# Expert feed-forward in 512-row tiles, after six and then two graphs

**Profiler page.** One profiled execution on the slowest core, in us unless ns is written; L12 is line 12 of the kernel. 1 busy time (PEld: TensorE's weight loads), 2 busy tenths in 40 slices (PEclk: granted clock), 3 DMA queues, 4 the chain that ended last, 5 costly groups with the idle time before them and its releaser, 6 DMA issues.

```text
span 1003.4 us, 25950 instructions
## 1 busy us (share of the span) xinstructions
PE 871.5 (87%) x7464; PEld 739.1 (74%) x7464; DVE 664.6 (66%) x2449; ACT 547.7 (55%) x1272; POOL 483.0 (48%) x710
## 2 busy tenths in 40 slices
PE   1989989999899976777777767988988899999998
PEld 1778767777678765555455547988988799999997
DVE  7567787877877667544444585776865476666663
ACT  0746766766667744455455630333333676666664
POOL 3433787777676666900260037777771142222220
PEclk9999999999999978999999998998989999999999
DMA  9540641414242045455353219876866500101011
GB/s 369 217 169 1 258 169 52 195 47 175 103 165 70 27 129 164 127 146 149 106 140 96 81 56 326 253 223 200 248 198 189 147 2 3 44 2 43 2 44 43
DMA packets 72659, 129.89 MB, mean 129 GB/s; under 512 B 10184, under 2 KB 55496, under 8 KB 70475
## 3 DMA queue, kind: packets, MB, share of 16 engines
q1 hardware_dynamic: 64330, 111.44, 32.8%
q0 software_dynamic: 8192, 16.79, 5.8%
HBM read 103.03 MB, written 25.17 MB: 128 GB/s over the span
## 4 chain that ended last, share of the span: by engine, by line
PE 59%; DVE 12%; POOL 12%; issue 10%; ACT 2%; DVEq 2%; DMA 2%; SPq 0%; ACTq 0%; POOLq 0%
PE ps L1149 11%; PE ps L1412 10%; POOL work L895 10%; PE ps L1434 5%; PE ps L759 5%; PE ps L1422 4%; PE ps L1428 3%; PE ps L1137 3%; PE ps L1159 3%; PE ps L744 3%; DVE adjT L787 2%; PE ps L1020 2%; PE ps L1423 2%; PE ps L1132 2%; DVEq L789 1%
## 5 line engine op out<-in xcount | busy, mean ns | idle before, releaser
L520 POOL DMA_INDIRECT expert_rows<-work x128 | 131.6, 1028 | 42.0 <-issue 29.1
L895 POOL DMA_INDIRECT work<-expert_out,work x128 | 130.3, 1018 | 43.9 <-issue 37.2
L1412 PE MATMUL ps<-work,adjT 128*128 128x129 f32 x1024 | 131.8, 282 | 20.0 <-DVE work L1283 20.0
L1412 PEld LDWEIGHTS ps<-work,adjT 128*128 128x128 f32 x1024 | 122.8, 196 | 20.0 <-issue 20.0
L1020 PE MATMUL ps<-work,adjT 128*128 128x128 f32 x1024 | 133.7, 287 | 0.3 <-DVE work L968 0.3
L1020 PEld LDWEIGHTS ps<-work,adjT 128*128 128x128 f32 x1024 | 128.6, 204 | 0.6 <-DVE work L968 0.6
L1074 DVE TENSOR_TENSOR work<-adjT,ws 128x512 f32<-128x512 f32 x128 | 88.3, 692 | 60.3 <-PE ps L1149 59.4
L1149 PE MATMUL ps<-work 128*128 128x128 f32 x1024 | 126.0, 276 | 0.0
L771 ACT ACTIVATE adjT<-ps,eb 128x256 f32<-128x256 f32 x156 | 65.5, 471 | 100.8 <-PE ps L744 72.0
L1149 PEld LDWEIGHTS ps<-work 128*128 128x128 f32 x1024 | 120.4, 193 | 0.1
L759 PE MATMUL ps<-ew,adjT 128*128 x936 | 81.6, 228 | 35.6 <-DVE adjT L787 27.2
(11 more groups left out here) (191 smaller groups left out, 1824.0 us busy)
## 6 DMA issues: line engine op xcount, KB each, us to landing
adjT<-in_adjT SPq DMA_DIRECT2D x8, 4096.0 KB, 14.0
adjT<-in_adjT SPq DMA_DIRECT2D x64, 512.0 KB, 4.9
adjT<-expert_rows SPq DMA_DIRECT2D x78, 128.0 KB, 2.2
expert_out<-adjT SPq DMA_DIRECT2D x78, 128.0 KB, 2.2
adjT<-in_wr SPq DMA_DIRECT2D x16, 512.0 KB, 3.5
out<-x SPq DMA_DIRECT2D x4, 1024.0 KB, 3.8
x<-in_x SPq DMA_DIRECT2D x1, 3072.0 KB, 31.3
expert_rows<-work SPq DMA_DIRECT2D x18, 128.0 KB, 1.8
```

The source lines that it names most:

```text
L520: G.indirect_dma_start(xs_rows, bass.IndirectOffsetOnAxis(slot[:, ring, k, i:i + 1], 0), zhl[:, ring, i, :], None).then_inc(r_scat[phase(t ...
L895: G.indirect_dma_start(yg[:, par, i, k, :], None, y_rows[t.n // TP], bass.IndirectOffsetOnAxis(places[:, par, i, k:k + 1], 0)).then_inc(c_ ...
L1412: mm = M.matmul(ps[:, t.s % 2, 0:D + 1], adjT[:, p, i, m * P:(m + 1) * P], xn[:, p * TB + m, :], start=(m == 0), stop=(m == TB - 1))
```

**Starting point.**

- time, median of 3 runs: 1003.71 us (1001.25 to 1007.7)
- the profiled execution's own time: 1005.23 us
- its span in the profile: 1003.4 us
- busy: PE / DVE / ACT / POOL: 871.5 / 664.6 / 547.7 / 483.0 us
- first layer, L744, 468 matmuls of 256 columns: 70.9 us busy, 24.4 us idle before
- second layer, L759, 936 matmuls of 128 columns: 81.6 us busy, 35.6 us idle before
- gathers, L895, 128 indirect DMAs: 130.3 us busy, 43.9 us idle before
- chain that ended last: PE 59%, DVE 12%, POOL 12%, issue 10%

**Task.**

```python
# x: (8 graphs, 1024 nodes, 128); adj: (8, 1024, 1024)
x = x + _L0_gnn_ref(_layernorm(x), adj, ...)   # stage A: adj @ x, 512-wide MLP, RMS norm, SiLU
x = x + _L0_ffn_ref(_layernorm(x), ...)        # stage B: the experts, touched by the change
x = x + _L1_gnn_ref(_layernorm(x), adj, ...)   # stage C: x, s_in * and s_out * around adj @ x
x = x + _L1_ffn_ref(_layernorm(x), ...)        # stage D: routed layers 256 -> 256

def _L0_ffn_ref(x, gamma, beta, Wr, br, W1, b1, W2, b2):   # 8 experts, top 2, 128 -> 256 -> 128
    xn = layernorm(x) * gamma + beta
    top_vals, top_idx = jax.lax.top_k(xn @ Wr + br, 2)
    w = softmax(top_vals)
    for e in range(8):
        h = gelu(xn @ W1[e] + b1[e])
        y = y + (h @ W2[e] + b2[e]) * w_full[..., e, None]
```

**Modification.** The phases of stage B become six graphs and two in place of four and four, and a tile has 512 rows in place of 256. The most tiles that the phases can need are then 31 and 15, 46 in all (23,552 rows in place of 19,968). Loaded tiles have 4 buffers in place of 8 and outputs 3 in place of 4; the transposes have one PSUM bank in place of two. The second-layer weights of a tile's expert, until now read by TensorE at an address held in a register, are copied by a DMA queued on SyncE into one of three buffers at fixed addresses. Buffers of stages B and C move in the work space, and stage C waits for some more of stage B before it writes over it. The scaling by `s_in` and `s_out` stays where it was.

```diff
-TS = 256
+TS = 512
 PH = 2
-TP = T // PH
-NTP = (2 * B * N // PH + E * (TS - 1)) // TS
-NT = PH * NTP
-CAP = B * N // PH + TS
-PHASE_ROWS = E * CAP + TS
+TPS = (48, 16)
+T0S = (0, 48)
+NTS = tuple((2 * n * P + E * (TS - 1)) // TS for n in TPS)
+N0S = (0, NTS[0])
+NT = sum(NTS)
+CAPS = tuple(n * P + TS for n in TPS)
+ROWS = tuple(E * c + TS for c in CAPS)
+R0S = (0, ROWS[0])
...
-ZIN = 8
-YO = 4
+G0S = tuple(n // RT for n in T0S)
+ZIN = 4
+YO = 3
+W2R = 3
...
-        yo = wb([YO, TS // P, D])
+        wy = carver(XN_AT)
+        yo = wy([YO, TS // P, D])
+        w2t = wy([W2R, 2 * HB * D], F16)
 
         B_START = T + 11
         B_BEGUN = T + LAG_A - B_START
-        STORE_LAG = ZIN + 4
-        ADJ_EVERY = 4
+        W2_LAG = ZIN - 1
+        STORE_LAG = ZIN + 2
+        ADJ_EVERY = 3
...
-                    if j == NTP - 4:
+                    b, q = j % ZIN, tile_phase(j)
+                    if j == N0S[1] - 4:
                         route_end_sp(sp, 1)
                     if j == 0:
                         sp.wait_ge(s_agg, T - TB)
                         sp.wait_ge(s_dout, T - TB)
-                    if j % NTP == 0:
-                        sp.wait_ge(r_tab, q + 1)
-                        sp.wait_ge(r_padded[q], PADDED)
-                        for ring in range(RINGS):
-                            sp.wait_ge(r_scat[q][ring], SCATTERED)
+                    if j == N0S[q]:
+                        rows_ready(sp, q)
...
+                t = j - W2_LAG
+                if 0 <= t < NT:
+                    if t == 0:
+                        sp.wait_ge(s_aggt, T)
+                        sp.wait_ge(b_w2, 1)
+                    at_least(sp, b_y, t - (W2R - 1))
+                    e = sp.value_load(etab[0:1, t:t + 1], min_val=0, max_val=E - 1)
+                    sp.dma_start(w2t[:, t % W2R], ew2[:, bass.ds(e, 1), :].rearrange("p a b -> p (a b)")).then_inc(b_w2t[t % W2R], 16)
+                t = j - STORE_LAG
+                if t >= 0:
                     sp.wait_ge(b_out, t + 1)
-                    q, k = divmod(t, NTP)
+                    q = tile_phase(t)
+                    k = t - N0S[q]
...
-                at_least(pe, b_zt, t.n - 1)
-                tr = ps[:, t.n % 2].bitcast(F16)[:, 0:2 * TS].rearrange("p (h q) -> p h q", h=2)
+                at_least(pe, b_zt, t.n)
                 for s in range(TS // P):
                     for h in range(2):
-                        mm = M.transpose(tr[:, h, s * P:(s + 1) * P], zin[:, b, s, h * D:(h + 1) * D], ident16[:])
+                        mm = M.transpose(zT_ps[:, h, s * P:(s + 1) * P], zin[:, b, s, h * D:(h + 1) * D], ident16[:])
                 mm.then_inc(b_tr, 1)
             if t := tile(1):
                 e = pe.value_load(etab[0:1, t.n:t.n + 1], min_val=0, max_val=E - 1)
                 if t.n == 0:
                     pe.wait_ge(s_aggc, T)
+                if t.n == 1:
                     pe.wait_ge(s_u, T)
                 pe.wait_ge(b_zt, t.n + 1)
                 at_least(pe, b_f32, t.n - 1)
                 for c in range(HB):
                     for n, (a, w) in enumerate(((0, 0), (0, 1), (1, 0))):
-                        mm = M.matmul(ps[:, 2 + t.n % 2, c * TS:(c + 1) * TS],
+                        mm = M.matmul(ps[:, 1 + 2 * (t.n % 2) + c, 0:TS],
                                       ew1[:, bass.ds(e * 2 + w, 1), c * P:(c + 1) * P].rearrange("p a b -> p (a b)"),
                                       zTb[:, t.n % 2, a], start=(n == 0), stop=(n == 2))
                 mm.then_inc(b_h, 1)
             if t := tile(3):
-                e = pe.value_load(etab[0:1, t.n:t.n + 1], min_val=0, max_val=E - 1)
                 if t.n == 0:
                     pe.wait_ge(s_stc, T)
-                    pe.wait_ge(b_w2, 1)
+                if t.n == 1:
+                    pe.wait_ge(s_x, T)
+                pe.wait_ge(b_w2t[t.n % W2R], 16 * (t.n // W2R + 1))
                 pe.wait_ge(b_lo, t.n + 1)
                 at_least(pe, b_out, t.n - 1)
                 for s in range(TS // P):
                     for c in range(HB):
                         for n, (a, w) in enumerate(((0, 0), (0, 1), (1, 0))):
                             k = w * HB + c
-                            mm = M.matmul(ps[:, 4 + t.n % 2, s * D:(s + 1) * D], hhl[:, t.n % 3, a, c * TS + s * P:c * TS + (s + 1) * P],
-                                          ew2[:, bass.ds(e, 1), k * D:(k + 1) * D].rearrange("p a b -> p (a b)"),
+                            mm = M.matmul(ps[:, 5 + t.n % 2, s * D:(s + 1) * D], hhl[:, t.n % 3, a, c * TS + s * P:c * TS + (s + 1) * P],
+                                          w2t[:, t.n % W2R, k * D:(k + 1) * D],
                                           start=(c == 0 and n == 0), stop=(c == HB - 1 and n == 2))
                 mm.then_inc(b_y, 1)
...
-                V.tensor_copy(zTb[:, t.n % 2].rearrange("p h q -> p (h q)"), ps[:, t.n % 2].bitcast(F16)[:, 0:2 * TS]).then_inc(b_zt, 1)
+                V.tensor_copy(zTb[:, t.n % 2].rearrange("p h q -> p (h q)"), zT_ps.rearrange("p h q -> p (h q)")).then_inc(b_zt, 1)
...
         wc = carver()
-        yg = wc([2, TB, 2, D])
         xnC = wc([2, TB, D])
         xsC = wc([2, TB, D])
+        soft = wc([TB, D])
         qC = wc([2, D])
+        YG_AT = 5 * TB * D + 2 * D
+        wc = carver(YG_AT)
+        yg = wc([2, TB, 2, D])
+        gexp = wc([T])
...
-                    if t.n % TP == 0:
-                        pool.wait_ge(r_back, t.n // TP + 1)
-                        b_is_over(pool, t.n // TP)
+                    q = phase(t)
+                    if t.n == T0S[q]:
+                        pool.wait_ge(r_back, q + 1)
+                        b_is_over(pool, q)
...
+                        if t.g == 1:
+                            b_is_over(dve, 1)
...
                     pe.wait_ge(c_adj[1 - par], graph_loads(t) * (TB * 16))
+                    if t.n == 0:
+                        pe.wait_ge(b_zt, NT)
+                        pe.wait_ge(b_f32, NT)
```

More of the change, by code:

```diff
@@ L54 @@
 RINGS = UA // RT
-GP = TP // RT
-ZIN = 8
-YO = 4
+G0S = tuple(n // RT for n in T0S)
+ZIN = 4
+YO = 3
+W2R = 3
 UD = 16
@@ L166, in build @@
         back = sb("back", [P, T, 2], U32)
-        WORK = 11776
+        WORK = 12032
         work = sb("work", [P, WORK])
@@ L186, in carver @@
             return carve
-        xs_rows = nc.dram_tensor("expert_rows", [PH * PHASE_ROWS, 2 * D], F16, kind="Internal").ap()
-        y_rows = [nc.dram_tensor(f"expert_out{q}", [NTP * TS, D], F32, kind="Internal").ap() for q in range(PH)]
+        xs_rows = nc.dram_tensor("expert_rows", [sum(ROWS), 2 * D], F16, kind="Internal").ap()
+        y_rows = [nc.dram_tensor(f"expert_out{q}", [NTS[q] * TS, D], F32, kind="Internal").ap() for q in range(PH)]
         block = ctx.enter_context(nc.Block())
@@ L302, in build @@
         b_load = [sem(f"b_load{k}") for k in range(ZIN)]
+        b_w2t = [sem(f"b_w2t{k}") for k in range(W2R)]
         b_tr = sem("b_tr")
@@ L322, in build @@
         rows_f = carver()([4, H0 + 2 * D])[0:3]
+        XN_AT = (RINGS + 2) * RT * D
         xn = wa([UA, D + 1])
@@ L350, in build @@
         zrow = wa([TS // P, 2 * D], F16)
+        zT_ps = ps[:, 0].bitcast(F16)[:, 0:2 * TS].rearrange("p (h q) -> p h q", h=2)
         aggT_ps = ps[:, 2].bitcast(F16)[:, 0:2 * P].rearrange("p (h q) -> p h q", h=2)
@@ L372, in build @@
         pad = wt([PH, E], I32)
[L373 to L380, removed]
+        iota_t = wt([NTS[0]])
+        e_f = wt([NTS[0]])
+        b_f = wt([NTS[0]])
+        wh = wt([TPS[0], E])
+        back_f = wt([TPS[0], 2])
+        at_over = at_t[0]
+        hit2 = wt([TPS[0], 2, E])
+        at_t[0] = at_over
+        over = wt([NTS[0], E])
+        part = wt([NTS[0], E])
         CONST_ROWS = [(sel3[:], "c_sel3"), (rows_f[:, 0, :], "rows")]
@@ L422, in phase, with tile_phase @@
         def phase(t):
-            return t.n // TP
+            return 0 if t.n < T0S[1] else 1
+        def tile_phase(j):
+            return 0 if j < N0S[1] else 1
         def ring_free(eng, t):
[L428 to L431, removed]
+            before = group(t) - RINGS
+            if before >= 0:
+                q = 0 if before < G0S[1] else 1
+                eng.wait_ge(r_scat[q][t.s // RT], ((before - G0S[q]) // RINGS + 1) * (2 * RT * 16))
         def route_dve_stats(dve, tile):
@@ L589, in route_table_dve @@
             V = nc.vector
-            it = iota_t[0:1]
+            n, mine = NTS[q], slice(N0S[q], N0S[q] + NTS[q])
+            it, ef, bf = iota_t[0:1, 0:n], e_f[0:1, 0:n], b_f[0:1, 0:n]
+            ov, pt = over[0:1, 0:n], part[0:1, 0:n]
             if q == 0:
                 dve.wait_ge(r_iota, 16)
[L593 to L602, removed]
+            link(dve, V.tensor_tensor(ov, it.unsqueeze(2).to_broadcast([1, n, E]),
+                                      first_t[0:1, 1:E + 1].unsqueeze(1).to_broadcast([1, n, E]), ALU.is_ge))
+            V.tensor_reduce(ef, ov, AX_X, ALU.add)
```

(100 more changed lines are left out.)

2 lines of the change are left out of this document (removed).

**Estimate beforehand.** The prediction took stage B to be bound by TensorE's sequence, then stage C by GpSimd's gathers. It summed 1003.7 - 14 (stage B steps) + 3 (losses) to about 992.5 us, range 979 to 1005 us.

**After the run.** The edit saved 5.2% of the run time.

The changed kernel takes 949.73 us (945.22 to 956.25, 4 runs) against 1002.48 us for the kernel before beside it: a ratio of 0.9475, 95% interval 0.9398 to 0.9553. The medians are 52.8 us apart; the two profiled executions, from which all rows are taken, are 60.0 us apart (spans of 943.4 and 1003.4 us). Times are medians of fast executions; the kernel further down with only the second layer fixed also had one execution of 2031.11 us, which is left out and which nothing here explains.

The account below looks back on a forecast made before the run.

Parts of the forecast that it names:

- What bounds stage B: Stage B: TensorE's own sequence sets the step, not its columns; 3.02 us per 256-row tile, with bursts busy 2.23 us.
- The step of 4.6 us for a 512-row tile: Stage B: old step 2.95 us plus 1.65 us burst growth; 49 steps take 225 us in place of 239, 14 less.
- The addresses in registers: Stage B, second layer: weights at fixed addresses may take a few tenths from the gap ahead of L759.
- About 3 us for larger zero-row writes and fewer buffers: Stage B: larger zero-row writes, one transpose bank and a longer drain cost about 3 us.
- From there on: After the second graph's statistics (618.6 us): GpSimd's gathers pace stage C, 24.2 us a graph, unchanged; earlier savings reach the end.
- The new split in six graphs and two: Start of the gathers: fewer tiles before the first gathers change nothing, as these wait for the statistics anyway.

**Why the prediction was wrong.**

The forecast was 992.5 us, in a range of 979 to 1005 us; measured were 949.73 us. The direction was right, the size was not. The step that failed is the price of one 512-row tile, 4.6 us, which was the old tile's time with all its gaps plus the growth of its bursts; an undisturbed tile took 3.08 us, since the gaps did not carry over.

**The main cause.** Stage B, the experts, was bound by TensorE's own instruction stream: for each tile it loaded the expert's number from a table into a register twice and did address arithmetic on registers, and that took 2.9 us while the matmul columns of a 256-row tile need only 1.49 us. With the second layer reading its weights at a fixed address (those of expert 0 for every tile, so that the choice of the expert is left out), and tiles still of 256 rows, the kernel took 946.44 us, 54.8 us less than before: the whole gain. A tile of 512 rows has the same loads and arithmetic for twice the columns. With 512-row tiles and the register addresses kept, the kernel took 948.29 us. So the two parts of the change are two cures for one cost, and each alone is enough.

**The price of the parts.** A step is the time from one tile's second-layer burst to the next one's; medians are given. At 256 rows, taking out the second layer's address arithmetic but keeping its table load gave 973.02 us and a step of 2.36 us in place of 2.87; taking out the load as well gave 1.74 us. One load more than before gave 1040.00 us, 35 us slower, and 3.47 us a step. So a table load took about 0.6 us of the stream, and the arithmetic of the second layer 0.5 us.

**What bounds stage B: right.** The prediction said that TensorE's sequence and not its columns sets the step. It did not go on to ask what the sequence consists of. The label on the gap ahead of the second layer did not help. In the kernel before, in the waits of TensorE from 400 to 580 us (total us, times, longest; L744 is the first layer, L759 the second):

```profile
PE ps L759 <- DVE adjT L787: 24.0, 52, 0.7
PE ps L744 <- issue: 17.7, 58, 0.5
```

The first line names a VectorE instruction, L787, which splits the result of the first layer. But the second layer of a tile runs one step after the split of that tile, and the split that the label names is the next tile's:

```profile
440.46 0.68 DVE L787 TENSOR_TENSOR adjT<-adjT 128x512 f16<-128x512 f32 x1
443.34 0.68 DVE L787 TENSOR_TENSOR adjT<-adjT 128x512 f16<-128x512 f32 x1
```

The second layer's burst at 444.35 us needs the first of these, which ended 3.2 us before it; the second ended 0.3 us before it. In the kernel with 256-row tiles and the second layer's weights at a fixed address VectorE did the same work, and in the same stretch of time these two waits are nearly gone (L758 is the second layer there):

```profile
PE ps L744 <- DVE adjT L782: 17.2, 10, 7.4
...
PE ps L758 <- DVE adjT L786: 4.6, 3, 2.2
...
PE ps L744 <- issue: 0.6, 3, 0.2
```

The three that are left of the second layer stand near the end of the stage (511.6 to 538.1 us). The new line on top, of the first layer, comes from stalls; its longest is the one at the change of phase, told below. So in both lines of before the stream arrived late, after the semaphore had come.

**The step of 4.6 us for a 512-row tile: the term that failed.** The prediction took the step of 2.95 us with all its gaps and added the growth of the bursts, 1.65 us. The growth was only 0.3 us too high: the busy times of the three bursts went from 0.39 + 0.85 + 0.99 to 0.61 + 1.46 + 1.50 us, 1.34 us more. The other 1.2 us were the gaps, which went, and the ends of bursts, which overlap with the next one. Stream and columns overlap, and all runs fit a step that is the longer of the two and not their sum. The stream grows little with the tile (the step is at most 3.3 us with both loads), and the columns grow to 2.99 us. Measured were 3.08 us undisturbed and 3.77 us as a mean with all stalls. From the first transposes to the last second-layer burst are 183.7 us, where the sum had 225 us for 49 steps (46 tiles and a lag of 3) and 3 us more for losses: 44 us too much, as much as the forecast was off (43 us). Two errors partly cancel in it: with 3.08 us for a step the sum would have had 151 us, 33 us too little for the stalls.

**The addresses in registers: noticed, but not seen as the cause.** The prediction gave the fixed addresses "a few tenths" of a step and left them out of the sum. For 512-row tiles that was rather too much: with the weights copied to fixed addresses the undisturbed step is 3.08 us, with register addresses 3.18. But with 256-row tiles the second layer's load and arithmetic took 1.1 us of each step, and it is this that a larger tile hides.

**About 3 us for larger zero-row writes and fewer buffers: too small, and the size of the writes was not it.** At the change of phase, where the tiles of the first graphs end, SyncE issues nine writes of zero rows between two loads of tiles, and eight of them took 8.4 us, as they did before with half the bytes (8.3 us). The next load waits behind them: the step there took 13.8 us, 10.7 us above 3.08. Before, these writes caused no gap. But more buffers for loaded tiles would not have been enough: the kernel with 256-row tiles, eight such buffers and a fixed address has a step of 9.75 us at the same place, as VectorE waits 7.83 us for a store queued behind the writes. A short step lays the stall bare. In all, the 45 steps of the changed kernel take 169.9 us, 31 us above 45 x 3.08.

**From there on: right.** The gathers of GpSimd pace the graphs as before (23.9 us for one, 24.2 before), and the 58.5 us won by the statistics of the second graph came through to the end. The new split in six graphs and two was taken to be neutral; with four and four the kernel took 953.37 us (ratio 0.9532, 0.9501 to 0.9562, against 0.9475, 0.9398 to 0.9553), so it is worth a few us at most.

**What stays open.** Four quite different kernels (256 rows with one or no load, 512 rows with one or two) all end within 4 us of each other. That is not because their steps are worth the same: 77 steps of 1.63 us, undisturbed at 256 rows with one load, are 126 us, and 45 of 3.08 us are 139 us, yet first to last they take 169.5 and 169.9 us. The kernel with small tiles has larger stalls: above its undisturbed step it loses 16 us in its first nine steps, 12 at the change of phase and 13 in its last thirteen; the changed kernel loses 10 in its first nine, 12 at the change of phase and 7 in its last eleven. The first stretch lies beside the end of stage A, the last beside the start of stage C; no run took them apart. So the equal times show that either cure is enough here, and not that the two are worth the same elsewhere.

**What to carry to other kernels.**

For an engine that reads addresses from a table at run time, work out two times for a step: that of its columns or elements, and that of its instructions (loads into registers, arithmetic, matmuls). If the two overlap, as here, the step is the longer one. A larger tile or fixed addresses then pay only until the columns are the longer, and the second of the two brings nothing more. A gap that the profile labels with another engine is to be checked against what stands in the own stream ahead of that instruction, above all a register load, and the time at which the very tile that is waited for was ready.

**What the runs showed of the hardware.**

- A load of one table entry into a TensorE register took 0.6 us of its stream, in two ways of measuring it (0.60 us added, 0.62 us taken away; the second may be a little too small, as the step that is left, 1.74 us, is near its 1.49 us of columns). The arithmetic for the second layer's addresses, in one burst of 12 matmuls, took 0.5 us.
- Such arithmetic also spreads the matmuls: 12 of 128 columns took 0.83 us from the start of the burst to that of the next one, and 0.67 us at a fixed address, 56 ns each.
- In the undisturbed step of the changed kernel 24 pairs of weight load and matmul of 128 columns take 1.34 us, 55.8 ns each, and six of 512 columns 1.29 us, 215 ns each. The Trainium skill, "TensorE: Matmul & The Clock Gate", section "Back-to-back issue gap", gives 134 and 518 cycles at 2.4 GHz for a single gap, which the trace agrees with. For a stream with weight loads the same section gives about 81 and 131 ns; the trace differs, and the measurement decides.
- After an idle time of 8.8 us the six matmuls of 512 columns took from 464.91 to 467.44 us, 422 ns each, twice as long as before it. The windows of the changed kernel show the granted clock: 1.00 (2.4 GHz) in a busy stretch before it, 0.54 just after, which is mostly the lower level of 1.2 GHz.

```profile
440.00:450.00 10.00, 9.22 (x105) 6.52 (x103) 7.00 (x10) 6.32 (x10) 0.00 (x0) 1.00 0.79 241
...
464.00:469.60 5.60, 5.60 (x39) 3.80 (x40) 1.82 (x2) 1.73 (x3) 0.00 (x0) 0.54 0.82 256
```
(stretch, us, then busy us and instructions of PE, PEld, DVE, ACT and POOL, the granted clock, the DMA share and GB/s)
